# Graph layers with a dense residual: norm products in two banks, layer work ahead of the dense steps, look-ups six groups ahead

## What was changed

Blocks of odd number that are worked in layer 0 or between layers 0 and 1 have their centred products in BK[3], the others in BK[7]. In layer 0 the new rows of the sources go to BK[0], and TensorE's rows and transposes back, ScalarE's copies of both and its copy of the scan stand ahead of the step's dense steps; so do SyncE's stores of the layer. VectorE's scan stands ahead of the dense steps in every layer, and within a dense step the reciprocal of the second deviation goes behind the making of pT. In layer 2 the bias is added by VectorE as it takes the rows, in place of a product of TensorE and a copy of ScalarE. Look-ups are six groups ahead instead of twelve. The small tiles lie in one buffer.

```diff
@@ -196,6 +198,9 @@
...
+        EARLY = 6
+
+
@@ -209,7 +214,7 @@
...
         pool_tick, dve_order = sem("pool_tick"), sem("dve_order")
-        slots_set, slots_found = sem("slots_set"), sem("slots_found")
+        slots_set, slots_found = sem("slots_set"), [sem(f"slots_found{k}") for k in range(EARLY)]
         gathered = [sem(f"gathered{k}") for k in range(8)]
@@ -274,6 +279,13 @@
...
             return 0 if l < 2 else min(max(s - 1, 0), NG[2]) if l == 2 else NG[2]
+
+
+        TURNS = {k - 2 for kind, l, i, steps in ITEMS for k in steps if l == 0 or (kind, l) == ("between", 1)}
+        OTHER_BANK = [q for q in sorted(TURNS) if q >= 0 and q % 2]
+
+        def norm_bank(q):
+            return BK[3] if q in OTHER_BANK else BK[7]
@@ -489,9 +501,11 @@
...
                     before(l, s)
+                if kind == "step" and l == 0:
+                    after(l, s)
                 for k in steps:
                     dense(k)
-                if kind == "step":
+                if kind == "step" and l:
                     after(l, s)
@@ -562,27 +576,23 @@
...
-            def look_up(t):
-                g_.indirect_dma_start(
-                    out=slot_i[:, t:t + 1], out_offset=None, in_=sm_d,
-                    in_offset=bass.IndirectOffsetOnAxis(ap=src_i[:, t:t + 1], axis=0),
-                    bounds_check=node_bound, oob_is_err=False).then_inc(slots_found, 16)
-
-            EARLY = 12
-            for t in range(GRP[1][EARLY][0]):
-                look_up(t)
-            g_.wait_ge(slots_found, GRP[1][EARLY][0] * 16)
+            def look_up(g):
+                for t in range(GRP[1][g][0], sum(GRP[1][g])):
+                    g_.indirect_dma_start(
+                        out=slot_i[:, t:t + 1], out_offset=None, in_=sm_d,
+                        in_offset=bass.IndirectOffsetOnAxis(ap=src_i[:, t:t + 1], axis=0),
+                        bounds_check=node_bound, oob_is_err=False).then_inc(slots_found[g % EARLY], 16)
+
+            for g in range(EARLY):
+                look_up(g)
...
             for g in range(NG[1]):
-                if g >= EARLY:
-                    g_.wait_ge(slots_found, sum(GRP[1][g]) * 16)
+                g_.wait_ge(slots_found[g % EARLY], sum(GRP[1][j][1] for j in range(g % EARLY, g + 1, EARLY)) * 16)
                 gather("h", g, h_d, slot_i, g3, slot_bound)
                 if EARLY + g < NG[1]:
-                    t0, w = GRP[1][EARLY + g]
-                    for t in range(t0, t0 + w):
-                        look_up(t)
+                    look_up(EARLY + g)
             g_.wait_ge(rows_normal, NG[1] + 1)
@@ -653,15 +663,16 @@
...
                     pe.wait_ge(p_ready, q + 1)
-                    if q >= 1:
-                        pe.wait_ge(z_ready, q)
+                    bank = norm_bank(q)
+                    if (same := [j for j in range(q) if norm_bank(j) is bank]):
+                        pe.wait_ge(z_ready, same[-1] + 1)
                     for t in range(n):
-                        nc.tensor.matmul(BK[7][:, t * (D + 1):(t + 1) * (D + 1)], pT[q % 3][:, t * D:(t + 1) * D], KC[:, :],
+                        nc.tensor.matmul(bank[:, t * (D + 1):(t + 1) * (D + 1)], pT[q % 3][:, t * D:(t + 1) * D], KC[:, :],
                                          start=True, stop=True)
...
                         o = SUB * (D + 1) + t
-                        last = nc.tensor.matmul(BK[7][:, o:o + 1], p2[q % 2][:, t * D:(t + 1) * D], KC[:, D:D + 1],
+                        last = nc.tensor.matmul(bank[:, o:o + 1], p2[q % 2][:, t * D:(t + 1) * D], KC[:, D:D + 1],
                                                 start=True, stop=True)
@@ -691,6 +702,10 @@
...
                 pe.wait_ge(srcT_ready, n)
+                if l == 0 and g >= 2:
+                    pe.wait_ge(rows_taken, g - 1)
+                if l == 1 and g == 0:
+                    pe.wait_ge(rows_taken, FIRST[1])
                 for t in range(w):
@@ -738,12 +753,16 @@
...
                 b = B3[:, (OFF_B0, OFF_B1, OFF_B2)[l]:][:, 0:D]
-                pe.wait_ge(srcT_ready, n + 1)
+                pe.wait_ge(srcT_ready, min(n + 2, NG[0]) if l == 0 else n + 1)
                 pe.wait_ge(rows_taken, n)
-                nc.tensor.matmul(BK[3][:, 0:c], ones3[:, :], bc_mid(b, w), start=True, stop=False)
+                if l == 1 and g == 0:
+                    pe.wait_ge(z_ready, OTHER_BANK[-1] + 1)
+                bank = BK[3] if l else BK[0]
+                if l != 2:
+                    nc.tensor.matmul(bank[:, 0:c], ones3[:, :], bc_mid(b, w), start=True, stop=False)
                 for t in range(w):
-                    last = nc.tensor.matmul(BK[3][:, t * D:(t + 1) * D], XT[n % 2][:, t * P:(t + 1) * P], M[l][:, :],
-                                            start=False, stop=(t == w - 1))
+                    last = nc.tensor.matmul(bank[:, t * D:(t + 1) * D], XT[n % 2][:, t * P:(t + 1) * P], M[l][:, :],
+                                            start=(l == 2), stop=(l == 2 or t == w - 1))
                 last.then_inc(rows_made, 1)
@@ -768,12 +787,13 @@
...
                     pe.wait_ge(back_taken, s - 1)
+                    pe.wait_ge(rows_taken, s)
                     for r in range(R):
...
                     pe.wait_ge(sums_ready, s)
-                    pe.wait_ge(rows_taken, s)
+                    pe.wait_ge(z_ready, max(q for q in OTHER_BANK if q <= max(k for _, l_, s_, ks in ITEMS for k in ks if (l_, s_) < (0, s)) - 2) + 1)
                     for r in range(R):
@@ -784,6 +804,10 @@
...
                         messages(l, s)
+                    if l == 0 and 0 <= s < NG[0]:
+                        rows(l, s)
+                    if l == 0 and 0 <= s - 1 < NG[0]:
+                        back(l, s - 1)
                 for k in steps:
@@ -800,9 +824,9 @@
...
                 if kind == "step":
-                    if l != 1 and 0 <= s - 1 < NG[l]:
+                    if l == 2 and 0 <= s - 1 < NG[l]:
                         back(l, s - 1)
-                    if 0 <= s < NG[l]:
+                    if l and 0 <= s < NG[l]:
                         rows(l, s)
@@ -865,7 +889,7 @@
...
                     q, y, n = a
-                    mean = BK[7][:, 0:n * (D + 1)].rearrange("p (t f) -> p t f", f=D + 1)[:, :, D]
+                    mean = norm_bank(q)[:, 0:n * (D + 1)].rearrange("p (t f) -> p t f", f=D + 1)[:, :, D]
                     act.wait_ge(q_made, q + 1)
@@ -944,8 +968,7 @@
...
                     act.wait_ge(x_kept[g % 4], (g // 4 + 1) * 16)
-                nc.scalar.activation(g3[:, t0:t0 + w, :], cut(BK[3][:, 0:c], D), ACT.Copy if l == 2 else ACT.Relu
-                                     ).then_inc(rows_taken, 1)
+                nc.scalar.activation(g3[:, t0:t0 + w, :], cut(BK[0][:, 0:c], D), ACT.Relu).then_inc(rows_taken, 1)
@@ -997,16 +1020,20 @@
...
                         deviation(s - 1)
+                    if l == 0 and 0 <= s < NG[0]:
+                        take_rows(l, s)
+                    if l == 0 and 0 <= s - 1 < NG[0]:
+                        take_back(l, s - 1)
+                    if l == 0 and 0 <= s < NG[0]:
+                        nodes(l, s)
                 for i, k in enumerate(steps or [None]):
...
                         dense(k)
-                    if i == 0 and kind == "step" and 0 <= s < NG[l]:
+                    if i == 0 and kind == "step" and l and 0 <= s < NG[l]:
                         nodes(l, s)
                 if kind == "step":
-                    if l != 1 and 0 <= s - 1 < NG[l]:
+                    if l == 2 and 0 <= s - 1 < NG[l]:
                         take_back(l, s - 1)
-                    if l != 1 and 0 <= s < NG[l]:
-                        take_rows(l, s)
                     if l == 1 and 0 <= s - 1 <= NG[1]:
@@ -1157,6 +1184,7 @@
...
             nc.vector.tensor_tensor(IM, M[2][:, :], ident[:, :], ALU.add).then_inc(dense_weights, 1)
+            nc.vector.tensor_copy(B2R[:, :], BR[:, OFF_B2:OFF_B2 + D])
             link(nc.vector.tensor_reduce(mean1[:, 0:1], BR[:, OFF_B2:OFF_B2 + D], AX.X, ALU.add))
@@ -1189,7 +1217,7 @@
...
                     v.wait_ge(y_mean2, q + 1)
-                    nc.vector.tensor_tensor(var1[q % 2][:, 0:n], BK[7][:, SUB * (D + 1):SUB * (D + 1) + n], m2[q % 2][:, 0:n],
+                    nc.vector.tensor_tensor(var1[q % 2][:, 0:n], norm_bank(q)[:, SUB * (D + 1):SUB * (D + 1) + n], m2[q % 2][:, 0:n],
                                             ALU.subtract).then_inc(y_variance, 1)
@@ -1207,15 +1235,9 @@
...
                     for t in range(n):
-                        last = nc.vector.scalar_tensor_tensor(out=Z[y][:, t * D:(t + 1) * D], in0=BK[7][:, t * (D + 1):t * (D + 1) + D],
+                        last = nc.vector.scalar_tensor_tensor(out=Z[y][:, t * D:(t + 1) * D], in0=norm_bank(q)[:, t * (D + 1):t * (D + 1) + D],
```

(44 more changed lines are left out.)

## The program it belongs to

```python
def _L0_gnn_ref(...):
    h = node_feat @ W_emb + b_emb
    norm = _edge_norm(etype, dst, h.dtype)
    for l in range(2):
        W = jnp.einsum('rb,bdf->rdf', w_coe[l], bases[l])
        msg = jnp.einsum('nd,rdf->rnf', h, W)[etype, src] * norm
        h = jax.ops.segment_sum(msg, dst, num_segments=N) + h @ self_loop[l]
        h = relu(bn_gamma[l] * (h - bn_mean[l]) * rsqrt(bn_var[l] + 1e-3) + bn_beta[l])
    return h
def _L1_gnn_ref(...):
    h = _rgcn(...)   # per type: mean of x[src] at dst, @ Wr; plus x @ root + bias
    return _gat(h, ...)   # 4 heads, softmax over the edges of a node and its loop
x = layernorm(x + _L0_gnn_ref(x, ...))
x = layernorm(x + _L1_gnn_ref(x, ...))
```

## Where the time went without the edit

| what | before |
|---|---|
| time, median of 3 (lowest to highest) | 1478.9 us (1473.51 to 1481.09) |
| profiled execution: time, span | 1480.97 us, 1479.2 us |
| mean granted TensorE clock | 0.931 |
| busy: TensorE, weight loads, VectorE, ScalarE, GpSimd | 81%, 54%, 66%, 50%, 59% |
| 400 to 500 us (layer 0, one dense step a group): TensorE, VectorE, ScalarE | 87.86, 49.68, 47.46 us of 100 |
| 1000 to 1100 us (layer 2): TensorE, VectorE, ScalarE | 100.00, 61.59, 25.63 us of 100 |
| chain that ended last, by engine | TensorE 40%, ScalarE 19%, VectorE 15%, issue 12%, GpSimd 7%, DMA 5% |

### Its profile

How to read it: one execution, slowest core, us unless ns; L and a number is a source line. 1 busy time by engine, 2 the same in 40 slices (tenths; PEclk the granted TensorE clock), 3 DMA queues, 4 the chain that set the end, 5 groups by cost and what they waited for, 6 DMA issues and landing times.

```text
span 1479.2 us, 20374 instructions
## 1 busy us (share of the span) xinstructions
PE 1204.9 (81%) x5839; PEld 791.4 (54%) x5839; DVE 975.4 (66%) x2597; ACT 737.8 (50%) x2002; POOL 870.6 (59%) x805
## 2 busy tenths in 40 slices
PE   0559879889888899899989979999999788529860
PEld 0145555555555666555555646556555665428750
DVE  5756535554555568888888866665665578869860
ACT  0125656665444696777777852222222468703330
POOL 5777777778788778777600047770000577605775
PEclk9969989999999999999999979999999889859995
DMA  5555756566776546666666332221211223202321
GB/s 133 124 179 167 154 109 159 139 193 207 226 230 194 165 123 200 198 203 207 217 208 210 117 93 57 68 59 50 62 50 35 73 86 113 91 14 83 101 70 34
DMA packets 192394, 192.47 MB, mean 130 GB/s; under 512 B 30652, under 2 KB 153445, under 8 KB 192044
## 3 DMA queue, kind: packets, MB, share of 16 engines
q1 hardware_dynamic: 163588, 167.00, 38.2%
q0 software_dynamic: 25184, 21.18, 5.8%
q10 hardware_dynamic: 3512, 2.99, 0.9%
HBM read 142.59 MB, written 66.19 MB: 141 GB/s over the span
## 4 chain that ended last, share of the span: by engine, by line
PE 40%; ACT 19%; DVE 15%; issue 12%; POOL 7%; DMA 5%; ACTq 1%; SPq 1%; DVEq 0%; POOLq 0%
PE BK L727 11%; POOL out L601 7%; PE BK L735 6%; DVE EW L1271 4%; PE BK L719 3%; ACT hT L892 3%; PE BK L745 2%; PE BK L659 2%; DVE CBM L1233 2%; ACT p L880 2%; ACT XD L981 2%; ACT G L981 2%; ACT Z L904 2%; PE BK L664 2%; ACT xT L886 2%
## 5 line engine op out<-in xcount | busy, mean ns | idle before, releaser
L541 POOL DMA_INDIRECT G<-l_d,slot_i x98 | 99.1, 1011 | 185.3 <-issue 185.3
L541 POOL DMA_INDIRECT G<-y_d,slot_i x98 | 108.3, 1105 | 160.0 <-issue 160.0
L735 PE MATMUL BK<-CBM,V 128*128 128x512 f32 (+1 forms) x400 | 179.4, 591 | 0.0
L659 PEld LDWEIGHTS BK<-KC,pT 128*128 128x128 f32 x782 | 105.9, 198 | 130.5 <-issue 130.0
L727 PE MATMUL BK<-CBM,V 128*128 128x512 f32 (+1 forms) x400 | 173.2, 586 | 0.0
L659 PE MATMUL BK<-KC,pT 128*128 128x129 f32 x782 | 119.2, 290 | 64.7 <-DVE Z L1210 64.7
L1233 DVE TENSOR_TENSOR CBM<-CBM,EW 128x2048 f32<-128x2048 f32 (+1 forms) x50 | 112.5, 2249 | 78.7 <-ACT EW L928 67.7
L601 POOL DMA_INDIRECT out<-CBM,lead_i x98 | 97.9, 999 | 83.5 <-ACT CBM L1029 54.3
L1271 DVE TENSOR_TENSOR_SCAN EW<-FLG,EW,BK 128x512 f32<-128x512 uint8 x96 | 120.1, 1251 | 28.7 <-PE BK L727 27.8
L1252 DVE SCALAR_TENSOR_TENSOR CBM<-TYP,EW 128x512 f32<-128x512 uint8 (+1 forms) x200 | 122.7, 676 | 19.7 <-PE BK L727 18.9
L541 POOL DMA_INDIRECT XD<-in_x,lead_i x98 | 115.0, 1174 | 29.9 <-issue 29.9
(11 more groups left out here) (311 smaller groups left out, 2590.5 us busy)
## 6 DMA issues: line engine op xcount, KB each, us to landing
CBM<-cb_d SPq DMA_DIRECT2D x48, 1024.0 KB, 7.4
XB<-in_x SPq DMA_DIRECT2D x130, 192.0 KB
out<-Z SPq DMA_DIRECT2D x130, 192.0 KB, 1.9
xs_d<-G SPq DMA_DIRECT2D x24, 256.0 KB, 8.1
hT_d<-EW SPq DMA_DIRECT2D x24, 256.0 KB, 2.3
h_d<-EW SPq DMA_DIRECT2D x24, 256.0 KB, 3.2
EW<-hT_d SPq DMA_DIRECT2D x24, 256.0 KB, 3.3
EW<-xs_d SPq DMA_DIRECT2D x24, 256.0 KB, 7.1
```

The costliest lines, as they stand in the source:

```text
L541: g_.indirect_dma_start(out=to[:, t, :], out_offset=None, in_=table, in_offset=bass.IndirectOffsetOnAxis(ap=idx[:, t:t + 1], axis=0), boun ...
L659: nc.tensor.matmul(BK[7][:, t * (D + 1):(t + 1) * (D + 1)], pT[q % 3][:, t * D:(t + 1) * D], KC[:, :], start=True, stop=True)
L735: last = nc.tensor.matmul(u, V[l][:, b * D:(b + 1) * D], cb[:, b, :], start=False, stop=(b == B - 1))
```

## Timing with the edit

| what | before | after |
|---|---|---|
| time, median of four executions (lowest to highest) | 1478.81 us (1473.51 to 1481.09) | 1462.64 us (1461.02 to 1463.93) |
| profiled execution: time, span | 1480.97, 1479.2 us | 1463.27, 1461.5 us |
| mean granted TensorE clock | 0.931 | 0.917 |
| busy: TensorE, VectorE, ScalarE, GpSimd | 81%, 66%, 50%, 59% | 82%, 67%, 49%, 60% |

A forecast was written before the change was run, and what follows sets the result against it. No engine was full in the first layer, where GpSimd's gathers would cap the gain; ScalarE bound the dense steps between, TensorE the third layer. Terms -32 + 6 - 8, about -34 us, gave 1445 us, range 1424 to 1466.

The forecast's parts named there:

- Layer 0, forecast -32 us: First layer: second bank and reordered work let TensorE run nearly full, three-dense-step steps about 17.3 us; gain counted 32 us.
- the cap: First layer: GpSimd gathers inputs at its own pace, last group needed just before 486.01 us; limits gain near 35 us.
- 47 us to be had: First layer, TensorE nearly full: 12 x 2.5 + 12 x 1.4 us over its steps, not all takeable.
- The look-ups: Before second layer's gathers: six groups of look-ups fewer take out about 35 us, so gathers starting at 520.40 us move along.
- Layer 1, forecast +6 us: Second layer: the scan delays VectorE's dense part, and with it ScalarE's, by perhaps 0.3 us a step.
- Layer 2, forecast -8 us: Third layer, TensorE is the chain: 25 bias products of 0.32 us fall away; VectorE, 60% busy, can add the bias.
- The dense steps between the layers: Between first and second layer: the 13 dense steps stay ScalarE's, 3.47 us each.
- The strongest other side: First layer's x loads, behind masked stores, stall steps 1 to 2 us; second layer loses 12: about 1490 us; slower 0.08.

## Looking back

### Why the prediction had the direction and half of the size

The change makes the kernel 1.05% faster (ratio 0.9895, 0.9867 to 0.9924): layer 0 gives 33.3 us, mostly through the order of the work, and layer 1 takes 15.1 us of it back, because VectorE's scan stands ahead of the dense work there. With the scan of layer 1 put back alone the kernel took 1439.18 us instead of 1462.64 us.

Of the 16.3 us by which the sum missed the two profiled executions' difference (-34 forecast, -17.7 measured), 9.1 are layer 1, 4.6 layer 2 and 3.9 the stretches without a term; layer 0 gave 1.3 more than forecast.

- Layer 0, forecast -32 us, measured -33.3 us. The forecast was that TensorE would run nearly full, with about 17.3 us for a step with three dense steps, and that GpSimd's gathers would cap the gain near 35 us. Such steps take 16.3 us where nothing is late (20.3 before), with TensorE busy in 32.95 of 33.00 us; but TensorE also waits 9.3 us for one gather and 6.9 us in six waits for others, and the chain lies on GpSimd up to 440.79 us. With the table of slots moved behind the gathers, in one execution, layer 0's last products started 26 us earlier: the cap is real. The forecast's 47 us to be had multiplies 2.5 us where its own 20.3 less 17.3 makes 3.0; since the cap and not the 47 set the term, nothing hung on it. With one bank alone the kernel took 1466.21 us: the second bank is worth 1.1 us a step, of which 3 us reach the end of layer 0. So the order reaches the cap without the bank; the bank without the order was not tried.
- The look-ups. The forecast said only that the gathers of layer 1 would move along, and they start 40 us earlier. What that is worth in the kernel as changed was not run. With the scan put back, twelve groups ahead instead of six cost 15 us (1454.6 against 1439.18 us).
- Layer 1, forecast +6 us, measured +15.1 us. This is the term that was mis-sized. The prediction saw that the scan delays VectorE's dense part and ScalarE's, and priced it at 0.3 us for every step (25 steps would make 7.5 us, not 6). Steps with one dense step lengthened by about that much, 0.40 us, from 10.55 to 10.95 us from scan to scan. The steps with two, which it did not price apart, lengthened from 13.96 to between 14.91 and 16.17 us, seven of them together by 11.4 us. There TensorE's second block waits 3.6 us (in six of the eight such steps) for the first block's Z, which the scan now holds back, and the rows that VectorE needs next stand behind that block in TensorE's list; the granted clock was 0.86 over the 12 us around one such wait, where in before it stayed at 1.00 around such a step, and two groups of products of the dense step then took 1.37 and 1.49 us instead of 0.81 us. The mean granted clock of the layer fell from 0.99 to 0.93. Whether a second bank in this layer too would take that wait away was not tried.
- Beneath the 15.1 us lie two parts of opposite sign. The order of the second reciprocal and pT was not priced at all. With the scan behind the dense step it is worth 10 us: layer 1 takes 291.45 us with the new order and 301.87 us with the old. With the scan ahead no such gain shows: the kernel before with only the scan moved had a layer 1 of 318.04 us, the changed kernel, which differs from it in more than this order, of 316.82 us. That pT then no longer stands between ScalarE and the scan would explain it; this is read from the list and was not tried. So the scan's place costs 25 us in the changed kernel, and 16 us in the kernel before.
- Layer 2, forecast -8 us, measured -3.4 us. The bias product of 0.32 us is gone from each group, and the row products take 0.99 instead of 1.09 us. But TensorE now comes 0.4 us sooner to the transposes into bank 1, before ScalarE, which waits for the scan first, has copied that bank out: 0.12 us of waiting, and 0.63 instead of 0.44 us for the transposes. A step shortens by 0.1 us. That ScalarE's copies set this floor is read from the trace and was not tried.
- The dense steps between the layers (+2.1 us) and the scores (+1.6 us) were put at nothing. No run isolates these 4 us, and they stay open; the scores and what follows took 330 to 336 us in the traces of the other runs, so that 1.6 us may be no more than the spread from one execution to the next.

The strongest other side was that loads of x, late behind the masked stores of layer 0, stall each step by 1 to 2 us while layer 1 loses 12 us, to 1490 us in all. Its second half came about, with 15.1 us. Of its first half one long wait came about: in layer 0 TensorE waited three times for loads of x, 11.6 us in all, 10.4 of them at one place (0.6 us in all before). A stall at each step did not show, and the end of layer 0 followed GpSimd's list all the same. Whether the masked stores made that load late was not tried.

### What to carry to other kernels

In a list that an engine runs in order, ask of each operation who waits for its result and who waits for what is put behind it: here one scan of 1.27 us, moved ahead of work on which two engines waited, cost 25 us in one layer. In the layer before, the same move, with others beside it, left TensorE busy in 32.95 of 33.00 us; there it was not tried alone. Price such a move on the longest kind of step (here that with two dense steps), and follow it over all engines until the same operation comes again. And where a gain is capped by another engine's list, look for what that list does next: with the cap lifted by moving the table of slots, the kernel took 1481.56 us in the one execution measured, 19 us more.

### What the runs showed of the hardware

VectorE's product of the coefficients (two inputs in the on-chip memory, 128x2048, 2.29 us) holds up GpSimd's issue of a gather. Where such an issue begins while that product runs, it ends 0.85 to 0.88 us after the product's end, however far in it began, and takes 1.9 to 2.9 us instead of 1.00 us (42 cases in the trace of after). An issue that began before the product is not held up, nor is the product: the first issue below takes 1.00 us, and the product its usual 2.29 us. Timelines of VectorE and GpSimd of after:

```profile
355.28 2.29 DVE L1261 TENSOR_TENSOR CBM<-CBM,EW 128x2048 f32<-128x2048 f32 x1 [1.65 <-ACT EW L952]
```

```profile
355.06 1.00 POOL L555 DMA_INDIRECT XD<-in_x,lead_i  x1 [0.30 <-issue]
356.36 2.08 POOL L555 DMA_INDIRECT XD<-in_x,lead_i  x1 [0.30 <-issue]
358.75 0.99 POOL L555 DMA_INDIRECT G<-in_x,src_i  x1 [0.31 <-issue]
```

The product ends at 357.57 us, the second issue at 358.44 us. About once a group this adds 0.9 to 1.9 us to the 10.4 us that eight issues take, in just the stretch where GpSimd's list sets the end of layer 0. The Trainium skill, page "SBUF — State Buffer", section "Who interferes with whom", says that a VectorE instruction with two inputs there contends with a GpSimd instruction that reads the same memory, and that the order of issue decides which of the two is blocked. The trace agrees where the issue comes second, with the 0.87 us that are left to it when the product is done; that a product is blocked by an issue ahead of it, no run here shows.
